# A gated scan whose keys and queries are repeated by products with identity columns, with the product of values and keys on GpSimd

## The diff under test

The raw values, keys, gates and queries of a batch are computed once, by float32 products with the four weights. Keys and queries are split in a high part (ScalarE) and a low part (VectorE) of a single-pass type, float32r. Repeated keys and queries of each step come from products of the two parts with identity columns ("pick"), added in PSUM. ScalarE copies the repeated keys to SBUF, GpSimd multiplies them by the values, and VectorE keeps the scan and the product with the queries. Products, states and copies have two buffers each, taken from storage of a later stage's weights. The two batches form one sequence of 16 steps; the second batch's raw products stand in the steps 2 to 5. Loops are written out.

The diff, without the old lines of the scan, which stand above:

```diff
@@ -582,122 +582,183 @@
     sp.dma_start(G.beta[:, :], I["L0_attn_beta"].partition_broadcast(P)).then_inc(G.loaded, 16)
-def gated_scan_mixer(nc, C, G, X, xn, xnT):
+def gated_scan_mixer(nc, C, G, E, X, xn, xnT):
     with Stage(nc, "mix0") as M:
         mixed = M.sb("mixed", [P, NT, D])
         W, gamma, beta, bf, Wg, Wout = G.W, G.gamma, G.beta, G.bf, G.W["Wg"], G.W["Wout"]
         with Stage(nc, "scan") as S:
-            krep_w = S.sb("krep_w", [P, HD, D])
-            qrep_w = S.sb("qrep_w", [P, HD, D])
-            with nc.Block() as block:
-                @block.vector
-                def _(dve):
-                    dve.wait_ge(G.loaded, 16 * 9)
-                    for j in range(HD):
-                        for rep, w in ((krep_w, W["Wk"]), (qrep_w, W["Wq"])):
-                            dve.tensor_copy(rep[:, j, :].rearrange("p (h i) -> p h i", i=HD),
-                                            w[:, j:D:HD].unsqueeze(2).to_broadcast([P, H, HD]))
-            scan_over_tokens(nc, C, S, W, bf, krep_w, qrep_w, xnT, mixed)
+            scan_over_tokens(nc, C, S, G, E, W, bf, xnT, mixed)
         normalise(nc, C, "mix0_norm", mixed, mixed, gamma=gamma[:, :], beta=beta[:, :])
         gate_and_project(nc, C, X, xnT, mixed, Wg, Wout)
...
+def scan_over_tokens(nc, C, S, G, E, W, bf, xnT, mixed):
+    STEPS_OF = BATCH * HD
+    EXTRA = {2: "v", 3: "f", 4: "k", 5: "q"}
+    pick = S.sb("pick", [P, HD, D], F32R)
+    vT = [S.sb(f"vT{b}", [P, SEQ]) for b in range(BATCH)]
+    gT = [S.sb(f"gT{b}", [P, SEQ]) for b in range(BATCH)]
+    kT = [[S.sb(f"kT{b}_{part}", [P, SEQ], F32R) for part in ("high", "low")] for b in range(BATCH)]
+    qT = [[S.sb(f"qT{b}_{part}", [P, SEQ], F32R) for part in ("high", "low")] for b in range(BATCH)]
+    scratch = ([E.W1T[:, e:e + 2, :].rearrange("p e f -> p (e f)") for e in range(0, NEXP, 2)]
+               + [E.W2T[:, e:e + 2, :, :].rearrange("p e m d -> p (e m d)") for e in range(0, NEXP, 2)])
+    sq, state = scratch[0:2], (scratch[2], scratch[7])
+    repeated, vk = scratch[3:5], scratch[5:7]
     p_k = [S.ps(f"p_k{k}", [P, SEQ]) for k in range(2)]
     p_q = S.ps("p_q", [P, SEQ])
     p_out = S.ps("p_out", [P, SEQ])
+    pick_ready, raw_ready = S.sem("pick_ready"), S.sem("raw_ready")
+    v_stored, g_stored, high_done, low_done = S.sem("v_stored"), S.sem("g_stored"), S.sem("high_done"), S.sem("low_done")
+    k_ready, q_ready, vk_done, sq_done = S.sem("k_ready"), S.sem("q_ready"), S.sem("vk_done"), S.sem("sq_done")
+    k_copied = S.sem("k_copied")
+    scanned, summed, out_stored = S.sem("scanned"), S.sem("summed"), S.sem("out_stored")
+    uses = [("v", 0), ("k", 0)]
+    for s in range(STEPS_OF):
+        uses.append(("K", s))
+        if s - 1 in EXTRA:
+            uses.append((EXTRA[s - 1], 1))
+    USE = {entry: k for k, entry in enumerate(uses)}
+    RAW = [("v", 0), ("k", 0), ("f", 0), ("q", 0)] + [(EXTRA[s], 1) for s in sorted(EXTRA)]
+    def bank_of(entry):
+        return {("f", 0): p_q, ("q", 0): p_out}[entry] if entry not in USE else p_k[USE[entry] % 2]
     with nc.Block() as block:
 
         @block.tensor
         def _(pe):
+            def free_bank(entry):
+                if USE[entry] >= 2:
+                    what, n = uses[USE[entry] - 2]
+                    if what == "K":
+                        wait(pe, k_copied, n + 1)
+                    elif what == "v":
+                        wait(pe, v_stored, n + 1)
+                    elif what == "f":
+                        wait(pe, g_stored, n + 1)
                     else:
+                        wait(pe, low_done, 2 * n + (2 if what == "q" else 1))
+            def raw(entry):
+                if entry in USE:
+                    free_bank(entry)
+                what, b = entry
+                for c in range(SEQ // CH):
+                    mm = pe.matmul(bank_of(entry)[:, c * CH:(c + 1) * CH], W["W" + what][:, :],
+                                   xnT[:, b * SEQ + c * CH:b * SEQ + (c + 1) * CH], start=True, stop=True)
+                mm.then_inc(raw_ready, 1)
+            def repeat(dst, j, parts):
+                for c in range(SEQ // CH):
+                    for x in range(2):
+                        mm = pe.matmul(dst[:, c * CH:(c + 1) * CH], pick[:, j, :], parts[x][:, c * CH:(c + 1) * CH],
+                                       start=(x == 0), stop=(x == 1))
+                return mm
+            def k_of(s):
+                b, j = s // HD, s % HD
+                free_bank(("K", s))
+                wait(pe, low_done, 2 * b + 1)
+                repeat(p_k[USE["K", s] % 2], j, kT[b]).then_inc(k_ready, 1)
+            def q_of(s):
+                b, j = s // HD, s % HD
+                wait(pe, g_stored, 1)
+                wait(pe, low_done, 2 * b + 2)
+                wait(pe, sq_done, s)
+                repeat(p_q, j, qT[b]).then_inc(q_ready, 1)
+            pe.wait_ge(G.loaded, 16 * 9)
+            for entry in RAW[:4]:
+                raw(entry)
+            pe.wait_ge(pick_ready, 1)
+            k_of(0)
+            q_of(0)
+            for s in range(STEPS_OF):
+                b, j = s // HD, s % HD
+                if s + 1 < STEPS_OF:
+                    k_of(s + 1)
+                    q_of(s + 1)
+                if s in EXTRA:
+                    raw((EXTRA[s], 1))
+                if j == 0:
+                    wait(pe, out_stored, b)
+                wait(pe, sq_done, s + 1)
+                for t in range(TPB):
+                    mm = pe.matmul(p_out[:, t * D:(t + 1) * D], sq[s % 2][:, t * P:(t + 1) * P], C.ident[:, :],
+                                   start=(j == 0 and t % TPC == 0), stop=(j == HD - 1), skip_group_check=True)
+                mm.then_inc(summed, 1)
 
         @block.scalar
         def _(act):
+            def store(entry):
+                what, b = entry
+                p = bank_of(entry)
+                wait(act, raw_ready, RAW.index(entry) + 1)
+                if what == "v":
+                    act.copy(vT[b][:, :], p[:, :]).then_inc(v_stored, 1)
+                elif what == "f":
+                    act.activation(gT[b][:, :], p[:, :], ACT.Sigmoid, bias=bf[:, 0:1]).then_inc(g_stored, 1)
+                else:
+                    act.copy((kT if what == "k" else qT)[b][0][:, :], p[:, :]).then_inc(high_done, 1)
+            def store_out(b):
+                wait(act, summed, (b + 1) * HD)
+                act.copy(mixed[:, b * TPB:(b + 1) * TPB, :], p_out[:, :].rearrange("p (t d) -> p t d", d=D)
                          ).then_inc(out_stored, 1)
+            for entry in [("k", 0), ("v", 0), ("q", 0), ("f", 0)]:
+                store(entry)
+            for s in range(STEPS_OF):
+                wait(act, k_ready, s + 1)
+                wait(act, vk_done, s - 1)
+                act.copy(repeated[s % 2], p_k[USE["K", s] % 2][:, :]).then_inc(k_copied, 1)
+                if s - 1 in EXTRA:
+                    store((EXTRA[s - 1], 1))
+                if s == HD:
+                    store_out(0)
+            store_out(1)
+        @block.gpsimd
+        def _(pool):
+            for s in range(STEPS_OF):
+                wait(pool, v_stored, s // HD + 1)
+                wait(pool, k_copied, s + 1)
+                wait(pool, scanned, s - 1)
+                pool.tensor_tensor(vk[s % 2], vT[s // HD][:, :], repeated[s % 2], ALU.mult).then_inc(vk_done, 1)
 
         @block.vector
         def _(dve):
+            def low(what, b):
+                parts = (kT if what == "k" else qT)[b]
+                wait(dve, high_done, 2 * b + (2 if what == "q" else 1))
+                dve.tensor_tensor(parts[1][:, :], bank_of((what, b))[:, :], parts[0][:, :].bitcast(F32), ALU.subtract
+                                  ).then_inc(low_done, 1)
+            for j in range(HD):
+                ins = dve.tensor_copy(pick[:, j, :].rearrange("p (h i) -> p h i", i=HD),
+                                      C.ident[:, j:D:HD].unsqueeze(2).to_broadcast([P, H, HD]))
+            ins.then_inc(pick_ready, 1)
+            low("k", 0)
+            low("q", 0)
+            for s in range(STEPS_OF):
+                b = s // HD
+                wait(dve, g_stored, b + 1)
+                wait(dve, vk_done, s + 1)
+                wait(dve, sq_done, s - 1)
+                dve.tensor_tensor_scan(state[s % 2], gT[b][:, :], vk[s % 2], 0.0, ALU.mult, ALU.add).then_inc(scanned, 1)
+                wait(dve, scanned, s + 1)
+                wait(dve, q_ready, s + 1)
+                wait(dve, summed, s - 1)
+                dve.tensor_tensor(sq[s % 2], state[s % 2], p_q[:, :], ALU.mult).then_inc(sq_done, 1)
+                if s - 1 in EXTRA and EXTRA[s - 1] in "kq":
+                    low(EXTRA[s - 1], 1)
...
-                gated_scan_mixer(nc, C, G, X, xn, xnT)
+                gated_scan_mixer(nc, C, G, E, X, xn, xnT)
```

More of the change, by code:

```diff
@@ L629, in _ @@
         def _(pe):
[L630 to L640, removed]
-                    else:
```

(3 more changed lines are left out.)

## The program it belongs to

```python
q = (x @ Wq).reshape(b, s, H, HD)
k = (x @ Wk).reshape(b, s, H, HD)
v = (x @ Wv).reshape(b, s, H, HD)
fg = jax.nn.sigmoid(x @ Wf + bf).reshape(b, s, H, HD)
...
def step(state, inp):
    qt, kt, vt, gt = inp
    state = state * gt[..., None] + vt[..., None] * kt[..., None, :]
    out_t = jnp.einsum('bhij,bhj->bhi', state, qt)
    return (state, out_t)
...
out = (out - mu) * jax.lax.rsqrt(var + EPS) * gamma + beta
out = out * jax.nn.silu(x @ Wg)
return out @ Wout
```

## Where the time went without the edit

| what | us |
|---|---|
| median of 3 runs (2448.26 to 2456.02) | 2449.88 |
| profiled execution, its time | 2446.53 |
| profiled execution, its span | 2444.8 |
| scan: start of the first and of the last product of values and keys | 83.8, 169.8 |
| 84 to 127 (first batch's steps): TensorE busy | 40.15 of 43.00 |
| 84 to 127: VectorE busy | 37.58 of 43.00 |
| VectorE: product 128x1024 / scan 128x1024, mean | 1.22 / 2.29 |
| VectorE idle ahead of values times keys: for keys / for the gate | 14.8 / 8.2 |
| ScalarE: copy 128x1024 out of PSUM, mean | 1.01 |
| TensorE: busy share of the whole span | 84% |

### One profiled run, no edit

The page is one execution under the profiler, slowest core; times in us unless marked ns, Lnnn a source line. Parts: engine busy times, 40 slices in busy tenths (PEclk is TensorE's granted clock), DMA queues, the critical chain, the costliest instruction groups (busy, mean ns, idle before and its releaser), DMA issues. The chain is left out here.

```text
span 2444.8 us, 38532 instructions
## 1 busy us (share of the span) xinstructions
PE 2044.5 (84%) x13713; PEld 1319.1 (54%) x13713; DVE 1600.4 (65%) x3152; ACT 1274.8 (52%) x2429; POOL 486.9 (20%) x512
## 2 busy tenths in 40 slices
PE   4885393699999983769999999999999975994898
PEld 3454361233333322655666666666666654883788
DVE  6775435688888833356777776777677756557555
ACT  4114122277777761246666666666666643442443
POOL 2000333122211213333222222222222121002000
PEclk9897696599999986979999999999999986997899
DMA  8000013101100001100000000000000030000000
GB/s 213 0 0 1 16 50 99 61 28 33 36 28 28 28 2 43 43 16 3 8 5 5 5 8 5 5 6 7 5 5 7 1 122 1 1 1 1 1 1 18
DMA packets 70021, 57.74 MB, mean 24 GB/s; under 512 B 19503, under 2 KB 61423, under 8 KB 69583
## 3 DMA queue, kind: packets, MB, share of 16 engines
q1 hardware_dynamic: 67342, 50.19, 7.4%
q0 software_dynamic: 2496, 5.13, 0.7%
HBM read 40.05 MB, written 13.93 MB: 22 GB/s over the span
## 5 line engine op out<-in xcount | busy, mean ns | idle before, releaser
L1926 DVE CUSTOM_DVE_ANT_0 mix_h_weights<-mix_h_p_s,mix_h_bias 128x1024 f32<-128x1024 f32 x256 | 312.9, 1222 | 230.6 <-PE mix_h_p_s L1763 179.6
L1459 ACT ACTIVATE mix_a_e<-mix_a_p_e 128x512 f32<-128x512 f32 (+3 forms) x768 | 328.2, 498 | 124.5 <-PE mix_a_p_e L1411 118.8
L1875 ACT ACTIVATE mix_h_weights<-mix_h_weights,mix_h_neg_max 128x1024 f32<-128x1024 f32 x256 | 294.8, 1151 | 90.2 <-DVE mix_h_neg_max L1926 90.0
L1763 PE MATMUL mix_h_p_s<-mix_h_k,mix_h_q 128*128 128x512 f32 x1024 | 332.3, 446 | 2.9 <-POOL mix_h_k L1713 2.9
L1487 DVE TENSOR_REDUCE mix_a_part_max<-mix_a_p_s 128x2 f32<-128x1024 f32 (+1 forms) x256 | 282.5, 1152 | 23.7 <-PE mix_a_p_s L1387 15.1
L1774 PE MATMUL mix_h_p_t<-ident,mix_h_weights 128*128 128x128 f32 x2048 | 265.4, 272 | 0.0
L1763 PEld LDWEIGHTS mix_h_p_s<-mix_h_k,mix_h_q 128*128 128x128 f32 x1024 | 180.2, 189 | 153.0 <-issue 128.6
L1774 PEld LDWEIGHTS mix_h_p_t<-ident,mix_h_weights 128*128 128x128 f32 x2048 | 239.0, 141 | 35.5 <-issue 0.8
L1791 PE MATMUL mix_h_p_y<-mix_h_turned,mix_h_V 128*64 128x512 f32 x1024 | 247.7, 605 | 0.0
L1867 ACT COPY mix_h_turned<-mix_h_p_t 128x512 f32<-128x512 f32 x256 | 150.0, 586 | 169.4 <-PE mix_h_p_t L1774 167.7
L1411 PE MATMUL mix_a_p_e<-mix_qs,mix_ks 50*128 50x512 bf16 (+3 forms) x768 | 186.0, 331 | 15.4 <-ACT mix_a_e L1459 10.8
(11 more groups left out here) (571 smaller groups left out, 3569.0 us busy)
## 6 DMA issues: line engine op xcount, KB each, us to landing
ffn_raw<-in_L_ffn_W_dram SPq DMA_DIRECT2D x8, 512.0 KB, 7.3
mix_qs<-mix_q SPq DMA_DIRECT2D x32, 96.0 KB
mix_ks<-mix_k SPq DMA_DIRECT2D x32, 96.0 KB
moe_b<-in_L_ffn_b_dram SPq DMA_DIRECT2D x1, 2048.0 KB, 10.0
mix_qs<-mix_q SPq DMA_DIRECT2D x32, 64.0 KB
mix_ks<-mix_k SPq DMA_DIRECT2D x32, 64.0 KB
ffn_wo<-in_L_attn_Wo_dram SPq DMA_DIRECT2D x64, 32.0 KB, 1.9
ffn_wg<-in_L_ffn_Wg_dram SPq DMA_DIRECT2D x4, 512.0 KB, 7.5
```

The source lines that it names most:

```text
L1459: act.activation(e[:, (m * NG + n) % 3, j % 2 * 2 + j // 2, 0:w], p_e[at % 3][:, 0:w], ACT.Exp).then_inc(e_done, 1)
L1763: mm = pe.matmul(slot[:, keys], q1[u % 2][:, queries], k[u % 2][:, keys], start=(part == 0), stop=stop, skip_group_check=True)
L1875: act.activation(weights[g % 3][:, :], weights[g % 3][:, :], ACT.Exp, bias=neg_max[:, g % 4:g % 4 + 1], scale=-1.0, accum_out=sums[u % 2][ ...
L1926: dve.tensor_tensor_reduce(weights[g % 3][:, :], p_s[t % 2][:, :], bias[u % 2][:, at:at + SEQ], 1.0, 3.0e38, ALU.add, ALU.min, neg_max[:, ...
```

## On the chip

New time over old: 1.0066, so slower.

The changed kernel took 2468.39 us, median of 6 runs (2461.02 to 2470.75), against 2449.66 (6 runs, 2448.26 to 2456.02): ratio 1.0066, 95% interval 1.0051 to 1.0081. It is slower, by 18.7 us. The profiled execution was the quickest of the six: 2461.02 us, with a span of 2459.3, 14.5 more than before. The median lies 7.4 us above it; of the slower executions no trace was kept, so where they lost more stays open. In a second comparison, further down, the same kernel took 2464.19, 15.3 more.

What follows compares the result with a forecast made beforehand. It took a two-step chain through TensorE, ScalarE, GpSimd and VectorE as the bound; +11, -8.2, +3.6, +2 and a first scan about 4 us later were called some 10 us slower: 2459 us, range 2447 to 2474.

Steps and rivals of the forecast that it cites:

- The bound before: In the scan of the kernel before, TensorE sets the step: three products of 1.72 us make 5.22; VectorE needs 4.73.
- The chain over two steps: In the scan, next keys wait behind a sum that waits for VectorE; two steps take 11.8 us (or 10.8).
- GpSimd's product at 3.20 us: Values times repeated keys on GpSimd, inside the chain: priced at 3.20 us, or 2.25 by the row of twice the size.
- 8.2 us of idle VectorE at the turn of the batches: Between the two batches of the scan, VectorE's idle 8.2 us were to disappear.
- Raw products and splits inside the steps: Second to fifth step: four raw products, half of their 7 us on either strand, +3.6; splits and stores +2.
- A first scan 4 us later: At the scan's start: first scan about 4 us later, behind four raw products, a copy and GpSimd.
- a longer step: Scan steps take 5.9 us instead of 5.22, some 11 us more over 16 steps.

## Review

### Why the prediction was right in direction and short in size

The main cause of the outcome: the copy on ScalarE and the product on GpSimd made the way from one keys' product to the scan longer, and that way is part of a chain in which the keys stand on TensorE behind a sum that waits for VectorE. Two steps took 11.21 us at full clock, 5.60 a step against 5.22 before, though no engine had more than 3.6 us of work in a step. That pace alone would not have made the kernel slower: 15 steps of it are 84.0 us, where the kernel before took 86.0 with its idle time at the turn of the batches. But what delayed TensorE now fell on the chain, two raw products of the second batch with 3.4 us and half the clock with some 8.5 (an estimate, worked out below), and the 15 steps took 95.8 us, 6.39 a step on average. With the product back on VectorE, straight from PSUM, the kernel took 2443.80 us against 2464.19; with the keys made one step earlier, in the order of issue alone, 2450.38.

**The bound before, three TensorE products of 1.72 us in a step of 5.22.** This held: TensorE was busy for 16.00 of 16.00 us from 104 to 120 us there. With products of 1 us TensorE no longer sets the step.

**The chain over two steps.** This was the core of the forecast, and it held: queries, sum, keys, copy, GpSimd, scan and product stand one behind the other in the trace, 11.21 us for two steps, where 11.8 were forecast.

**GpSimd's product at 3.20 us.** This is the term that was mis-sized. The forecast had two rows of the kernel before to choose from, a product of the same size that took 3.20 us and an operation on 2,048 elements that took 4.50, and reckoned with the first. Alone the product took 2.36 us, so half of the second, 2.25, was the nearer price. The kernel before could have told: a timeline of the stage that the row of 3.20 comes from shows VectorE at work beside it.

```profile
2241.50 1.22 DVE L2035 TENSOR_TENSOR mix_y<-xn,mix_re_c 128x1024 f32<-128x1024 f32 x1
...
2242.76 3.25 DVE L2036 TENSOR_TENSOR mix_y<-mix_y,mix_past 128x1024 f32<-128x1024 f32 x1
2245.00 3.20 POOL L2046 TENSOR_TENSOR mix_y<-mix_y,xn 128x1024 f32<-128x1024 f32 x1
2246.04 3.24 DVE L2037 TENSOR_TENSOR mix_y<-mix_y,xn 128x1024 f32<-128x1024 f32 x1
```

VectorE's operation of this size took 1.22 us at 2241.50, and 3.25 and 3.24 behind it. GpSimd's product of 3.20 began at 2245.00, while VectorE's of 2242.76 was under way, and ended 2.19 us after that one; VectorE's next began at 2246.04 and ended 1.08 us after GpSimd's. A time measured beside another engine was taken for a time alone. With 2.36 the forecast's chain gives 5.5 us a step, close to the 5.60 measured; handovers of 0.41 us in two steps in place of 0.25, and TensorE's products, longer by 0.11, make up the rest.

The Trainium skill, in "GPSIMD Engine Reference" (section 3.1, elementwise), gives 4497 ns for an addition of two inputs of 2,048 float32 elements; the trace of before has 4504. The Trainium skill, in "SBUF — State Buffer" (section "SBUF: two separate sides"), says that a VectorE operation with two SBUF inputs and a GpSimd operation that reads SBUF share a pair of ports, which whichever starts first holds for its whole instruction. The run with the keys made one step earlier agrees: 4.33 and 4.38 us for a scan of 2.29 behind a GpSimd product of 2.35.

**8.2 us of idle VectorE at the turn of the batches go.** They went: from the last product of one batch to the first of the next it was 13.0 us before and 5.8 after.

**Raw products and splits inside the steps, 5.6 us: 3.6 for the half of the raw products that lies on the chain, 2 for splits and stores.** The four steps that hold them took 6.7 us more than four others. Half of the raw products did lie on the chain, but at half clock for much of the time: 5.9 us for the two, in place of 3.4. For splits and stores the trace shows no delay on the chain.

**A first scan 4 us later.** It was 1.6 us later in the first profile (86.65 against 85.07), and 4.6 us later in a second profiled execution (89.70), where the granted clock ahead of it was 0.82 against 0.89 and 1.2 us had been lost before the scan's stage.

**Not in the sum: TensorE's clock and the shared access.** The forecast reckoned every TensorE product at the full clock that the rows of before had, and let GpSimd and VectorE overlap. In the changed kernel TensorE waited, and its granted clock fell to 0.71 to 0.85 in most stretches. Outside the steps with raw products the excess over 5.60 a step was 5.0 us, nearly all of it half clock: in three rounds of two steps TensorE needed 4.3 to 5.1 us from the queries to the keys in place of 2.70, 6.0 us more. With the 2.5 us that the two raw products took longer, half the clock comes to some 8.5 us of this execution, an estimate. Four of GpSimd's products had to wait for a scan (3.15 to 3.96 us in place of 2.36), but beside the chain, except in the last step. When six more products of zeros a step held the clock at 1.00 from 104 us on, the way from the first to the last product fell from 95.8 to 91.9 us only, and the kernel took 2461.91 us: the clock is not the whole loss.

The forecast's terms beside what the profiled execution shows, in us:

| term | forecast | measured |
|---|---|---|
| a longer step | +11 | +5.7 (15 steps, 0.38 each) |
| the turn of the batches | -8.2 | -7.8 (13.0 in place of a step of 5.22) |
| raw products and splits | +5.6 | +6.7 |
| a later first scan | +4 | +1.6 |
| half clock outside those steps | none | +5.0 |
| behind the last product, later stages | none | +3.0 |
| sum | +12.4 | +14.2 of the 14.5 |

The forecast's own terms add up to 12.4 us; it said some 10 and gave 2459, 9 us more than before, without a reason for the difference. That its sum came near the profiled execution is in part luck: the step was sized too long by about as much as the half clock, which it left out, cost. The two comparisons measured 18.7 and 15.3 us more than before, and what the median of the first lost beyond the profiled execution no trace shows.

### What to carry to other kernels

Work moved off an engine is only worth something where the new way does not lengthen the chain that releases that engine: count the whole round from one wait to the next, over as many steps as the buffers and the order of issue let it run, and set it beside the engines' own work. Where a chain of two steps is found, the order of issue is the cheapest thing to change: one product moved ahead of a sum gave 13.8 us here. What TensorE lost by its lower clock was lost in full here, as its products stood on that chain. And before a price is taken from a row, look at what ran beside it.

### What the runs showed of the hardware that was not expected

A VectorE scan with both inputs in SBUF and a GpSimd product of two SBUF inputs ran one after the other and never together. With the keys made one step earlier it was 4.33 us for a scan of 2.29 when GpSimd was 0.16 us ahead, 4.23 for a GpSimd product of 2.36 when the scan was 0.24 ahead. A VectorE product with one input in PSUM was not lengthened beside GpSimd (1.22). In this kernel the two operations that the change means to run side by side can't, so that scan and GpSimd's product take at least 4.4 us of each step together.

TensorE's granted clock, 1.00 through the scan of before, fell in the changed kernel to 0.71 from 168 to 184 us, where TensorE had waited for some us at a time. With the product back on VectorE it was 1.00 from 104 to 168. In the changed kernel it differed from one execution to the next: 0.82 and 0.89 in the same 16 us at the start, where the same raw product took 3.56 and 1.95 us.
